# Moving the weight splits and expert gates of a two-layer decoder off GpSimd, with shorter LayerNorm powers

### Which function is being tuned?

```python
def layer(x):
    x = x + attn(layernorm(x))            # A0, A1: rotary, 16 heads
    x = x + xattn(layernorm(x), ctx)      # X0 linear attention with a gate, X1 softmax attention
    x = x + ffn(layernorm(x))             # F0, F1: top 2 of 8 experts
def _layernorm(x, eps=1e-05):
    return (x - mean(x)) / sqrt(var(x) + eps)
# A1 normalises twice: after the layernorm, divide by max(|row|, 1e-12) and multiply by sqrt(512) * gamma
# F0, the gated expert: gate, up = split(h @ gate_up + bias)
#   gate = min(gate, 7); up = clip(up, -7, 7)
#   y = (gate * sigmoid(1.702 * gate) * (up + 1)) @ down + bias
# F1, the gated expert: y = (silu(h @ w1) * (h @ w3)) @ w2, plus a shared expert
```

### What was edited?

- In F0 the gate no longer uses GpSimd: ScalarE takes the sigmoid straight from PSUM, and VectorE does the rest in three operations (the clip of up; min and multiply; min and multiply). The lo part of the chunk d is made by VectorE in one piece. GpSimd keeps the indexed loads.
- In every LayerNorm VectorE adds eps, and GpSimd only takes the power of -0.5. In A1 the second normalisation is folded into the number that the power is taken of.
- In the front of A1 the own tile is put together after the four tiles have been normalised, and the lo parts of two query chunks are made by VectorE at the end of F0.
- In F1 ScalarE makes all hi parts and VectorE all lo parts of the chunks that load during it.
- In X0 the hi part of X1k and two context tiles go from VectorE to ScalarE, and the lo part of X1v from GpSimd to VectorE.
- At the front of F0, the order of loads, stores and lo parts is changed, and GpSimd does one norm between its row scatters.

```diff
@@ -335,18 +337,18 @@
...
 
         def hi_sem(chunk):
-            if chunk.startswith("F0") or chunk in ON_SCALAR:
-                return "w_hi_a"
-            return "w_hi_p" if chunk in ON_POOL else "w_hi"
+            if chunk in ON_POOL:
+                return "w_hi_p"
+            return "w_hi_a" if chunk.startswith(("F0", "F1")) or chunk in ON_SCALAR else "w_hi"
 
         def when_hi(chunk):
             return when(hi_sem(chunk), chunk)
 
         def lo_sem(chunk):
-            on_vector = chunk.startswith(("F0a", "F0b", "F1d")) or chunk in ("X1k", "X1ki", "X1q", "A1kv")
+            on_vector = chunk.startswith(("F0", "F1")) or chunk == "X1q" or chunk in ON_SCALAR
             return "w_lo_v" if on_vector and chunk not in ON_POOL else "w_lo"
@@ -497,7 +491,18 @@
             v.wait_ge(*when(*x_key[t]))
             v.bn_stats(st6[:, t, :], X[:, t, :]).then_inc(*mark("v_step", ("bn", (s, t))))
             v.wait_ge(*when("v_step", ("bn", (s, t))))
-            v.bn_aggr(mv[:, t, :], st6[:, t, :]).then_inc(*mark("mv", (s, t)))
+            v.bn_aggr(mv[:, t, :], st6[:, t, :]).then_inc(*mark("v_step", ("mv", (s, t))))
+            v.wait_ge(*when("v_step", ("mv", (s, t))))
+            var, square = mv[:, t, 1:2], rs[:, 1, t:t + 1]
+            if s == "A1":
+
+                least = 1e-24 / D
+                v.tensor_scalar(square, var, least, least * 1e-5, ALU.mult, ALU.add).then_inc(
+                    *mark("v_step", ("least", (s, t))))
+                v.wait_ge(*when("v_step", ("least", (s, t))))
+                v.tensor_scalar(square, square, var, None, ALU.max).then_inc(*mark("mv", (s, t)))
+            else:
+                v.tensor_scalar(square, var, 1e-5, None, ALU.add).then_inc(*mark("mv", (s, t)))
 
@@ -515,33 +520,10 @@
...
 
...
-            pool.wait_ge(*when("mv", (s, tiles[-1])))
-            var = mv[:, tt, 1]
-            half, mhalf, mone = (cs(n).broadcast_to([P, n_tiles]) for n in ("half", "mhalf", "mone"))
-
-            def link(n, ins):
-                ins.then_inc(*mark("rs_step", (s, tiles[0], n)))
-                pool.wait_ge(*when("rs_step", (s, tiles[0], n)))
-
-            link(0, pool.tensor_scalar(rs[:, 1, tt], var, 1e-5, None, ALU.add))
-            last = pool.tensor_tensor(rs[:, 0, tt], rs[:, 1, tt], mhalf, ALU.pow)
-            if s == "A1":
-                link(1, last)
-                link(2, pool.tensor_scalar(rs[:, 2, tt], var, float(D), None, ALU.mult))
-                link(3, pool.tensor_tensor(rs[:, 3, tt], rs[:, 2, tt], half, ALU.pow))
-                link(4, pool.tensor_tensor(rs[:, 2, tt], rs[:, 3, tt], rs[:, 0, tt], ALU.mult))
-                link(5, pool.tensor_scalar(rs[:, 3, tt], rs[:, 2, tt], 1e-12, None, ALU.max))
-                link(6, pool.tensor_tensor(rs[:, 2, tt], rs[:, 3, tt], mone, ALU.pow))
-                link(7, pool.tensor_tensor(rs[:, 3, tt], rs[:, 2, tt], rs[:, 0, tt], ALU.mult))
-                last = pool.tensor_scalar(rs[:, 0, tt], rs[:, 3, tt], float(D) ** 0.5, None, ALU.mult)
-            s_, by = mark("rs", (s, tiles[-1]))
-            last.then_inc(s_, by)
-            for t in tiles[:-1]:
-                counts.place("rs", (s, t), counts.at[("rs", (s, tiles[-1]))])
+        def ln_pool(pool, s, t):
+
+            pool.wait_ge(*when("mv", (s, t)))
+            pool.tensor_tensor(rs[:, 0, t:t + 1], rs[:, 1, t:t + 1], cs("mhalf"), ALU.pow).then_inc(*mark("rs", (s, t)))
 
@@ -1128,11 +1110,8 @@
                     ins.then_inc(*frees(("X0", "a", t, h)))
                 if t:
                     gated_lo(t - 1)
-                if t == 1:
-                    split_hi(v, "X1k")
-                if t == 2:
-                    split_lo(v, "X1k")
                 if t >= 2:
+                    split_lo(v, ("X1k", "X1v")[t - 2])
                     x1_dve_context(v, t - 2)
             for t in range(2):
                 add_to_x(v, t, ("X0", "y", t))
@@ -1181,8 +1160,9 @@
                 act.activation(PB[:, 2 + t % 2, :], PB[:, t % 2, :], ACT.Sigmoid).then_inc(*mark("sigm", t))
                 if t:
                     gated_hi(t - 1)
-                if t == 2:
-                    split_hi_act(act, "X1v")
+                if t in (1, 2):
+                    split_hi_act(act, ("X1k", "X1v")[t - 1])
+                    x1_act_context(act, t - 1)
             gated_hi(NT - 1)
@@ -1200,10 +1180,8 @@
                     pool.wait_ge(*freed(("X0", "a", t, h)))
                 pool.tensor_tensor(XN[:, t % 2, :], XN[:, t % 2, :], PB[:, 2 + t % 2, :], ALU.mult).then_inc(
                     *mark("gated", t))
-                if t == 2:
-                    split_lo(pool, "X1v")
             for t in range(NT):
-                ln_pool(pool, "F0", [t])
+                ln_pool(pool, "F0", t)
 
         def load_context(sp, s, c, tile):
             sp.dma_start(grid(CT[:, c % 2, :]), a["ctxT"][:, :, tile * P:(tile + 1) * P]).then_inc(*mark(f"ct{c % 2}", (s, c), 16))
@@ -1403,6 +1381,8 @@
                 pool.wait_ge(*when("xn", ("F0", t)))
                 for k in range(2):
                     n = k * NT + t
+                    if n == NT + 1:
+                        x1_pool_norm(pool, 3)
                     pool.indirect_dma_start(XD, bass.IndirectOffsetOnAxis(ap=spot_i[:, n:n + 1], axis=0), PB[:, 4 + t, :],
@@ -1544,19 +1526,23 @@
             x1_pe_context(pe, TEXT_JOBS + 1, "k")
             x1_pe_turn(pe, TEXT_JOBS)
 
+        def gate_up(b, h):
+            return bank(("F0", "u", b, h)).rearrange("p (m i c) -> p m i c", m=2, i=2)
+
         def f0_dve_gate(v, b, h):
             key = ("F0", "u", b, h)
-            ps = bank(key).rearrange("p (m i c) -> p m i c", m=2, i=2)
             v.wait_ge(*filled(key))
-            v.tensor_scalar(half_of(G0, h), ps[:, :, 0, :], 7.0, None, ALU.min).then_inc(*mark("gate_min", (b, h)))
-            v.tensor_scalar(half_of(U0, h), ps[:, :, 1, :], -6.0, 8.0, ALU.max, ALU.min).then_inc(*frees(key))
+            v.wait_ge(*when("sig", (b, h)))
+            v.tensor_scalar(half_of(U0, h), gate_up(b, h)[:, :, 1, :], -6.0, 8.0, ALU.max, ALU.min)
+            v.scalar_tensor_tensor(out=half_of(T0, h), in0=gate_up(b, h)[:, :, 0, :], scalar=7.0, in1=half_of(S0, h),
+                                   op0=ALU.min, op1=ALU.mult).then_inc(*frees(key))
 
         def f0_dve_act(v, b, h):
-            v.wait_ge(*when("glu", (b, h)))
             v.wait_ge(*freed(("F0", "u", b, h)))
             if b >= 2:
                 v.wait_ge(*filled(("F0", "aT", b - 2)))
-            v.tensor_tensor(half_of(3 + b % 2, h), half_of(U0, h), half_of(S0, h), ALU.mult).then_inc(*mark("act_f", (b, h)))
+            v.scalar_tensor_tensor(out=half_of(3 + b % 2, h), in0=half_of(T0, h), scalar=GLU_TOP, in1=half_of(U0, h),
+                                   op0=ALU.min, op1=ALU.mult).then_inc(*mark("act_f", (b, h)))
 
@@ -1584,19 +1570,19 @@
             f0_dve_spots(v)
             x1_dve_normed(v, 2)
             x1_dve_values(v, 2)
+            split_lo(v, "F0a0")
             x1_dve_context(v, 4)
             x1_dve_lo(v, 2)
             x1_dve_rows(v, 3)
+            f0_dve_more(v)
             x1_dve_normed(v, 3)
-            f0_dve_more(v)
-            split_lo(v, "F0a0")
             x1_dve_values(v, 3)
+            split_lo(v, "F0b0")
             x1_dve_context(v, 5)
             x1_dve_lo(v, 3)
+            x1_dve_rows(v, 4)
             f0_bias_lo(v)
-            x1_dve_rows(v, 4)
             x1_dve_normed(v, 4)
-            split_lo(v, "F0b0")
             x1_dve_values(v, 4)
             x1_dve_lo(v, 4)
             x1_dve_rows(v, 5)
@@ -1614,8 +1600,9 @@
                 if b + 1 < BLOCKS:
                     split_lo(v, f"F0a{b + 1}")
                 f0_dve_gate(v, b, 1)
+                f0_dve_act(v, b, 1)
                 split_lo(v, f"F0b{b + 1}" if b + 1 < BLOCKS else "X1ki")
-                f0_dve_act(v, b, 1)
+                split_lo(v, f"F0d{b}")
                 if b == BLOCKS - 2:
@@ -1631,6 +1618,8 @@
             v.wait_ge(*when("v_step", ("tw", 1)))
             v.tensor_tensor(tw[:, 2, :], tw[:, 1, :], tw[:, 0, :], ALU.mult).then_inc(*mark("v_step", ("tw", 2)))
             x1_dve_lo(v, TEXT_JOBS)
+            split_lo(v, "A1q0")
+            split_lo(v, "A1q1")
@@ -1643,24 +1632,27 @@
                 v.scalar_tensor_tensor(out=X[:, t, :], in0=QS[:, k * NT + t, :].bitcast(F32), scalar=tw[:, 2 * k, t:t + 1],
                                        in1=X[:, t, :], op0=ALU.mult, op1=ALU.add).then_inc(*mark("back", (k, t)))
             x_key[t] = ("back", (1, t))
-            v.wait_ge(*when(*x_key[t]))
-            if t == 0:
-                ins = v.tensor_scalar(X[:, OWN, :], X[:, t, :], cs("sel", t), None, ALU.mult)
-            else:
-                v.wait_ge(*when("own", t - 1))
-                ins = v.scalar_tensor_tensor(out=X[:, OWN, :], in0=X[:, t, :], scalar=cs("sel", t), in1=X[:, OWN, :],
-                                             op0=ALU.mult, op1=ALU.add)
```

(171 more changed lines are left out.)

### What does the profiler show before the change?

How to read it: one execution, slowest core, us unless ns; L and a number is a source line. 1 busy time by engine, 2 the same in 40 slices (tenths; PEclk the granted TensorE clock), 3 DMA queues, 4 the chain that set the end, 5 groups by cost and what they waited for, 6 DMA issues and landing times. The chain is left out here.

```text
span 867.0 us, 9247 instructions; the slowest of 8 cores (840.7 to 867.0 us)
## 1 busy us (share of the span) xinstructions
PE 704.1 (81%) x3151; PEld 492.7 (57%) x3151; DVE 572.0 (66%) x791; ACT 316.6 (37%) x514; POOL 367.5 (42%) x250
## 2 busy tenths in 40 slices
PE   7957999999998964789998788602858995999777
PEld 4843445578876743566665556401724462777555
DVE  6864236456389744689888888447436459882996
ACT  1112335712231412466575555300214413653201
POOL 6622203123234140466799996364253025240651
PEclk8968559999998977999999999855978996999979
DMA  6478149122033135998777767441293431812431
GB/s 175 146 218 205 52 121 289 56 74 74 1 121 122 53 118 173 303 307 288 265 266 284 256 232 245 176 133 40 82 241 98 105 81 66 214 70 103 141 115 67
DMA packets 53037, 133.88 MB, mean 154 GB/s; under 512 B 6992, under 2 KB 26960, under 8 KB 43392
## 3 DMA queue, kind: packets, MB, share of 16 engines
q1 hardware_dynamic: 46528, 103.15, 39.5%
q0 software_dynamic: 4304, 26.22, 8.7%
q10 hardware_dynamic: 2160, 3.93, 1.2%
HBM read 112.41 MB, written 19.66 MB: 152 GB/s over the span
## 5 line engine op out<-in xcount | busy, mean ns | idle before, releaser
L449 PE MATMUL PSUM<-WR,XT 128*128 128x512 f32 (+1 forms) x744 | 184.7, 401 | 5.4 <-issue 3.7
L449 PEld LDWEIGHTS PSUM<-WR,XT 128*128 128x128 f32 x744 | 139.3, 196 | 39.4 <-issue 9.7
L438 POOL TENSOR_TENSOR WR<-RAW,WR 128x2048 fp32r<-128x2048 f32 (+1 forms) x22 | 75.9, 3462 | 80.1 <-DVE WR L416 79.6
L466 PE MATMUL PSUM<-ident,PB 128*128 128x128 f32 x300 | 48.5, 298 | 71.7 <-DVE PB L512 40.8
L449 PE MATMUL PSUM<-WR,SRC 128*128 128x512 f32 x336 | 88.6, 420 | 2.3 <-DVE XT L476 1.6
L466 PEld LDWEIGHTS PSUM<-ident,PB 128*128 128x128 f32 x300 | 35.6, 149 | 84.9 <-DVE PB L512 42.7
L449 PEld LDWEIGHTS PSUM<-WR,SRC 128*128 128x128 f32 x336 | 66.6, 203 | 18.1 <-issue 4.4
L1559 DVE TENSOR_TENSOR PB<-PB 128x256 f32<-128x256 f32 x30 | 68.1, 2270 | 10.1 <-POOL PB L1755 9.4
L1755 POOL TENSOR_TENSOR PB<-PB 128x256 f32<-128x256 f32 x30 | 50.0, 1668 | 43.2 <-ACT PB L1663 42.9
L825 DVE TENSOR_REDUCE nmx<-PSUM 128x1 f32<-128x384 f32 (+3 forms) x48 | 28.2, 601 | 57.8 <-PE PSUM L745 57.6
L471 ACT ACTIVATE XT<-PSUM 128x512 fp32r<-128x512 f32 x49 | 27.8, 596 | 79.9 <-PE PSUM L466 79.6
(11 more groups left out here) (304 smaller groups left out, 1473.2 us busy)
## 6 DMA issues: line engine op xcount, KB each, us to landing
RAW<-weights_in SPq DMA_DIRECT2D x36, 1024.0 KB, 7.0
Q<-weights_in SPq DMA_DIRECT2D x6, 1024.0 KB, 6.0
CT<-ctxT_in SPq DMA_DIRECT2D x17, 256.0 KB, 3.7
AO<-weights_in SPq DMA_DIRECT2D x4, 1024.0 KB, 7.0
ROW<-weights_in SPq DMA_DIRECT2D x4, 1024.0 KB, 7.4
f_rows_in<-idle_rows SPq DMA_DIRECT2D x2, 1920.0 KB, 10.0
QS<-f_rows_in SPq DMA_DIRECT2D x15, 256.0 KB, 6.2
f_rows_out<-PB ACTq DMA_DIRECT2D x15, 256.0 KB, 4.7
```

The costliest lines, as they stand in the source:

```text
L438: eng.tensor_tensor(dst, raw_place(chunk)[1][:, :, cols], hi, ALU.subtract).then_inc(*split_mark(lo_sem(chunk), chunk, part))
L449: ins = pe.matmul(dst, lhs(l, kb), rhs(r, kb), start=first and kb == 0 and n == 0, stop=last and kb == blocks - 1 and n == 2)
L466: ins = pe.transpose(ps[:, g * P:(g + 1) * P], src[:, g * P:(g + 1) * P], ident[:])
```

### How long did it take before?

| what | value |
|---|---|
| time, median of 3 runs | 866.63 us (860.45 to 869.93) |
| profiled execution | 869.12 us; span of the slowest core 867.0 us |
| spans of the cores | 840.7 to 867.0 us |
| TensorE (PE) busy | 704.1 us, 81% |
| VectorE (DVE) busy | 572.0 us, 66% |
| GpSimd (POOL) busy | 367.5 us, 42% |
| ScalarE (ACT) busy | 316.6 us, 37% |
| mean granted clock of TensorE by core | 0.870 to 0.911 |

### What happened to the run time?

Run time went down by 8.5%.

The changed kernel takes 791.58 us (median of 4 runs, 789.06 to 793.5) against 863.98 us (4 runs, 860.45 to 869.93); the ratio is 0.9154, 95% interval 0.909 to 0.9218. It is 72 us faster, where the forecast took off 33.

A forecast was written before the change was run, and what follows sets the result against it. TensorE's order was taken as the bound, waiting in three stages for VectorE, which GpSimd stretches. Gains of 16 (F0's blocks), 10 (A1's front), 8 (F1) and 2 us (X0) sum to 36, less 3: 833 us, range 816 to 850.

The forecast's parts named there:

- The mechanism, that GpSimd's long operations stretch VectorE's: In three stages TensorE waits for VectorE, which GpSimd stretches; a 128x256 multiply takes 2.31 us, a 128x2048 one 2.28 us.
- F0's blocks, "so I count 16 us": F0's blocks: at most 30 us can come back; 16 us counted, as weight movement pushes the DMA share toward 0.9.
- F1, "I count 8 us": F1: TensorE busy 45.9 of 61 us, nine experts paced by blocked lo parts; 8 us gain counted.
- A1's front, 10 us: Front of A1: gain of 10 us from the blocked operation, three rounds of powers and putting the own tile later.
- the held-up operation: Front of A1: one 128x512 operation taking 4.82 us is blocked by GpSimd; freeing it gives about 4 us.
- three rounds of 2.5 us for the powers: Front of A1: three rounds of powers, now holding one GpSimd power each, give some 2.5 us each.
- X0, 2 us: Stage X0: the change gives 2 us.
- I take off 3 for waits in new places: Whole kernel: 3 us deducted from the 36 us sum for waits that turn up in new places.
- The other side, weights arriving too late because VectorE frees their places later,: F0's blocks: each of 15 takes 1.5 us more, kernel about 880 us; chance of slower by over 1%: 0.02.

### Why was the prediction right in direction and wrong in size?

The kernel was forecast at 833 us (816 to 850), 33 us less than before; it takes 791.6 us, 72 us less, below that range. The main cause of the measured 72 us: long GpSimd operations held up VectorE, and TensorE behind it, in three stages, and in a fourth the order of work kept stores and a norm back. The stages give -30.7 (blocks of F0), -15.9 (F1), -10.0 (front of A1) and -12.8 us (front of F0), 69.4 together. Put back alone, the edits of the blocks, of F1 and of F0's front each brought their stage back to the time before: 200.6, 53.2 and 56.2 us against 200.5, 53.2 and 56.1. Those of A1's front were not undone, so there the cause is read from the traces alone.

- **The mechanism, that GpSimd's long operations stretch VectorE's: right.** A 128x256 multiply of VectorE went from 2.31 to 0.42 us, and back to 2.24 us with both the gate step and the lo part of chunk d put back on GpSimd; TensorE then waited 23.8 us for it on one core, as before (23.9). The two parts need each other: the gate step on GpSimd alone costs 3.3 us, the lo part of d alone 15.3 us, both together all 30.7, since only then does each multiply follow a GpSimd step whose engine goes straight into a subtraction of 2.4 us.
- **F0's blocks, "so I count 16 us": the step that failed.** The prediction took TensorE's 30 us of idle time as a ceiling and halved it, because weights moved at 272 GB/s and a shorter stage would push the DMA share toward 0.9. The share did rise, to 0.94 at 312 GB/s on one core, and nothing came of it: twelve blocks in a row take 10.9 us each, with TensorE busy 95% of the stage. The stage gave 30.7 us. No row had shown TensorE waiting for a landing; the discount had no wait behind it. The ceiling was no strict one either: on core 5 idle time fell by 25.4 us, and TensorE's busy time by 5.4. VectorE's work was put at 10.7 us in a block and came to 9.8 (146.8 us in 15 blocks), so it fits.
- **F1, "I count 8 us": mis-sized.** Of TensorE's 15 idle us, 8 were counted; 15.9 us came back. On core 5 that is 11.0 us of idle time and 4.9 us of busy time, as the granted clock of the stage rose from 0.90 to 0.99. With the splits put back, a lo part of 1.22 us again takes 5.48 us beside GpSimd's, and F1 53.2 us.
- **The front of F0: no term at all.** The diff's changed order of loads, stores, lo parts and one norm was left out of the sum. It gave 12.8 us: 6.8 with the orders and 6.1 with the norm's place. Before, ScalarE waited 18.2 us there for one store that stood behind a load, and VectorE 8.6 us for a norm behind eight scatters; the list of waits of that stretch shows both.
- **A1's front, 10 us: the stage gave 10.0, but not by the terms as written.** They were 4 us for the held-up operation, three rounds of 2.5 us for the powers and a little for the own tile, which is 11.5 us and more. The held-up operation went from 4.82 to 0.54 us; what each of the other edits gave is not shown. X0, 2 us: its stage fell by 1.2 us, and no run undid that edit.
- **"I take off 3 for waits in new places":** none lengthened a stage. In the blocks VectorE is busy 86% and the DMA engines 94%, but TensorE still sets the pace.
- **The other side, weights arriving too late because VectorE frees their places later,** did not occur. Late weights did occur when GpSimd was loaded, but for another reason: the indexed loads stood behind GpSimd's own work. With the lo part of d back on it, or with idle work added, blocks 6 to 13 took 12.8 and 12.3 us each instead of 10.9, and ScalarE waited for their weights.

### What carries over to other kernels?

Where VectorE and GpSimd both work on SBUF, read VectorE's mean against the size: a small operation that takes as long as GpSimd's is waiting (here 2.31 us for 0.42), and the stretch comes back when GpSimd's work goes elsewhere, as far as another engine was waiting for it. Size a gain by the idle time of the engine that paces the stage, and discount it only for a wait that a row shows. Before adding work to GpSimd, see which loads stand behind it in its program. Read an order change by the waits at the place where it acts, as a store behind a load or a norm behind scatters can be worth as much as the arithmetic.

### What did the runs show of the hardware?

A GpSimd instruction that issues an indexed DMA takes longer beside VectorE too, also when VectorE's operation is a plain subtraction of two tiles in SBUF. In the changed kernel, core 5:

```profile
280.27 2.28 DVE L432 TENSOR_TENSOR WR<-Q,WR 128x2048 fp32r<-128x2048 f32 x1
...
281.12 2.27 POOL L1386 DMA_INDIRECT f_rows_in<-PB,spot_i  x1 [0.27 <-issue]
...
283.66 0.96 POOL L1386 DMA_INDIRECT f_rows_in<-PB,spot_i  x1 [0.27 <-issue]
```

The first ends 0.84 us after VectorE's subtraction; the next, which starts beside a VectorE operation with one of its two inputs in PSUM, takes 0.96 us in all. Seven microseconds later the same pair takes 2.43 us beside a subtraction and 0.96 us without one. The Trainium skill ("SBUF — State Buffer", section "Who interferes with whom") infers that `tensor_tensor` does not hold up descriptor generation, as it takes only the read interface. The rows differ from that for the instruction as a whole, and the measurement decides; but this instruction also reads its row numbers from SBUF, and which part of it waited the rows do not tell.

The scores of A0 took from 60.6 to 85.4 us on different cores for the same work, and the granted clock accounts for it: before, the stage's time multiplied by its mean granted clock is 60 to 64 us on each of the eight cores. A gain of one stage is better read from that stage on all cores than from the whole kernel.
